# Scaling softmax probabilities on VectorE instead of GpSimd, in a four-layer attention and mixture-of-experts kernel

## The edit

VectorE's `invert` becomes `normalise`: after the reciprocals it waits for its own semaphore and multiplies each of the eight tiles of the group by its column of reciprocals, in place, with one `tensor_scalar` per tile, and raises `probs_ready`. GpSimd's `normalise`, two `tensor_tensor` operations for the group, and its four calls in the list are gone. The order of VectorE's list is otherwise as it was.

```diff
-            def normalise(it, q):
-                pool.wait_ge(sem("rinv_ready"), 4 * it + q + 1)
-                r = rinv[:, q, :].rearrange("p (i t) -> p i t", t=2)
-                for t in range(2):
-                    a = probs[:, q, :, 0:P] if t == 0 else probs[:, q, :, P:3 * P]
-                    ins = G.tensor_tensor(a, a, r[:, :, t:t + 1].broadcast_to([P, 4, P * (t + 1)]), ALU.mult)
-                ins.then_inc(sem("probs_ready"), 1)
-
...
-                if old:
-                    normalise(it - 1, 3)
...
-                if now:
-                    normalise(it, 0)
...
                 if now:
-                    normalise(it, 1)
                     low_piece(it)
...
-                if now:
-                    normalise(it, 2)
...
-            def invert(it, q):
+            def normalise(it, q):
                 dve.wait_ge(sem("exp_done"), 4 * it + q + 1)
                 V.reciprocal(rinv[:, q, :], rowsum[:, q, :]).then_inc(sem("rinv_ready"), 1)
+                dve.wait_ge(sem("rinv_ready"), 4 * it + q + 1)
+                for k in range(8):
+                    a = probs[:, q, k // 2, 0:P] if k % 2 == 0 else probs[:, q, k // 2, P:3 * P]
+                    ins = V.tensor_scalar(a, a, rinv[:, q, k:k + 1], None, ALU.mult)
+                ins.then_inc(sem("probs_ready"), 1)
...
                 if old:
-                    invert(it - 1, 3)
+                    normalise(it - 1, 3)
...
                     mask_and_max(it, 1)
-                    invert(it, 0)
+                    normalise(it, 0)
...
                     mask_and_max(it, 2)
-                    invert(it, 1)
+                    normalise(it, 1)
...
                     mask_and_max(it, 3)
-                    invert(it, 2)
+                    normalise(it, 2)
```

## The computation

```python
def _attention(x, wq, wk, wv, wo, cos, sin, causal_bias):
    q = q * c + _rot_half(q) * sn
    k = k * c + _rot_half(k) * sn
    scores = jnp.einsum('bhqd,bhkd->bhqk', q, k) / jnp.sqrt(jnp.asarray(HD, x.dtype))
    scores = scores + causal_bias
    attn = jax.nn.softmax(scores, axis=-1)
    out = jnp.einsum('bhqk,bhkd->bhqd', attn, v)
    return out.transpose(0, 2, 1, 3).reshape(b, s, NH * HD) @ wo

for l in range(4):
    x = jnp.clip(x + _attention(_rms(x, ln1_w[l]), ...), -100.0, 100.0)
    x = jnp.clip(x + _moe(_rms(x, ln2_w[l]), ...), -100.0, 100.0)   # 2 of 8 experts per row
```

## Where the time went without the edit

| | before |
|---|---|
| time, median of 3 runs | 3220.04 us (3198.13 to 3229.98) |
| the profiled execution | 3212.85 us, span 3210.6 us |
| TensorE (PE) busy | 2579.9 us, 80% |
| VectorE (DVE) busy | 2366.5 us, 74% |
| ScalarE (ACT) busy | 1975.3 us, 62% |
| GpSimd (POOL) busy | 1874.9 us, 58% |
| chain that ended last | PE 54%, DVE 17%, ACT 15%, issue 5%, POOL 5% |
| mean granted TensorE clock | 0.922 of full speed |

### One profiled run, no edit

How to read it: one execution, slowest core, us unless ns; L and a number is a source line. 1 busy time by engine, 2 the same in 40 slices (tenths; PEclk the granted TensorE clock), 3 DMA queues, 4 the chain that set the end, 5 groups by cost and what they waited for, 6 DMA issues and landing times.

```text
span 3210.6 us, 66694 instructions
## 1 busy us (share of the span) xinstructions
PE 2579.9 (80%) x20342; PEld 2078.5 (65%) x20342; DVE 2366.5 (74%) x8711; ACT 1975.3 (62%) x7055; POOL 1874.9 (58%) x1701
## 2 busy tenths in 40 slices
PE   3277777998888888898888888888888978988772
PEld 2256656777667766677667767776667767776652
DVE  8887788886777776777777776787777777777443
ACT  2066656767667766676666766766667766776420
POOL 1156665556766676666666665666566656665423
PEclk7589999999999999999899999999999999999865
DMA  9522214764555535653555524543445434452664
GB/s 356 210 76 83 83 60 145 234 203 141 190 194 194 188 102 173 209 185 130 178 186 195 185 86 146 180 165 115 146 157 181 146 106 155 159 175 76 214 226 133
DMA packets 295873, 518.81 MB, mean 162 GB/s; under 512 B 40736, under 2 KB 166224, under 8 KB 295136
## 3 DMA queue, kind: packets, MB, share of 16 engines
q1 hardware_dynamic: 279136, 480.97, 43.9%
q0 software_dynamic: 16384, 33.59, 3.5%
HBM read 323.79 MB, written 106.73 MB: 134 GB/s over the span
## 4 chain that ended last, share of the span: by engine, by line
PE 54%; DVE 17%; ACT 15%; issue 5%; POOL 5%; SPq 2%; another core or an unknown queue 1%; DMA 1%; POOLq 0%; DVEq 0%; ACTq 0%
PE psum L849 9%; ACT arena L1125 7%; PE psum L867 7%; PE psum L926 5%; PE psum L824 5%; ACT arena L1133 3%; PE psum L976 3%; PE psum L869 3%; PE psum L906 3%; PE psum L908 2%; PE psum L907 2%; PE psum L977 2%; PE psum L978 2%; PE psum L1002 2%; PE psum L1001 2%
## 5 line engine op out<-in xcount | busy, mean ns | idle before, releaser
L1125 ACT ACTIVATE arena<-arena 128x128 f32<-128x128 f32 (+1 forms) x2048 | 902.6, 446 | 110.3 <-DVE arena L1728 109.9
L1389 POOL TENSOR_TENSOR arena<-arena 128x512 f32<-128x512 f32 (+1 forms) x512 | 746.7, 1479 | 181.9 <-DVE arena L1733 181.9
L1404 POOL TENSOR_TENSOR arena<-arena 128x512 f32<-128x512 f32 x320 | 402.2, 1284 | 576.7 <-DMA arena<-arena 576.6
L1133 ACT COPY arena<-psum 128x384 f32<-128x384 f32 x1024 | 448.5, 482 | 324.2 <-PE psum L849 296.9
L849 PE MATMUL psum<-arena 128*128 128x128 f32 x3072 | 471.7, 290 | 201.1 <-ACT arena L1133 164.6
L849 PEld LDWEIGHTS psum<-arena 128*128 128x128 f32 x3072 | 342.1, 145 | 314.2 <-ACT arena L1133 224.2
L824 PE MATMUL psum<-arena 64*128 64x128 f32 (+1 forms) x4096 | 428.3, 345 | 50.8 <-DVE arena L1724 34.2
L1724 DVE CUSTOM_DVE_ANT_0 arena<-psum,arena 128x256 f32<-128x256 f32 x1024 | 429.8, 420 | 0.0
L1703 DVE TENSOR_TENSOR arena<-psum,arena 128x512 f32<-128x512 f32 x640 | 393.2, 679 | 2.8 <-PE psum L908 2.6
L1125 ACT ACTIVATION_READ_ACCUMULATOR arena<-arena 128x1 f32 x2048 | 389.7, 190 | 0.0
L867 PE MATMUL psum<-arena 128*64 128x256 f32 x2048 | 346.0, 418 | 54.1 <-DVE xT_lo L1835 28.6
(11 more groups left out here) (210 smaller groups left out, 5602.4 us busy)
## 6 DMA issues: line engine op xcount, KB each, us to landing
gu<-gu_kept SPq DMA_DIRECT2D x320, 512.0 KB
wd<-wd_kept SPq DMA_DIRECT2D x320, 256.0 KB
arena<-arena SPq DMA_DIRECT2D x128, 384.0 KB, 3.0
arena<-arena SPq DMA_DIRECT2D x128, 256.0 KB
arena<-rows_in SPq DMA_DIRECT2D x320, 64.0 KB
rows_out<-arena SPq DMA_DIRECT2D x320, 64.0 KB
rows_in<-arena SPq DMA_DIRECT2D x34, 512.0 KB, 7.7
rows_out<-arena SPq DMA_DIRECT2D x34, 512.0 KB, 12.9
```

What stands on the lines that cost most here:

```text
L1125: ins = A.activation(a, a, ACT.Exp, bias=negmax[:, q, k:k + 1], accum_out=rowsum[:, q, k:k + 1])
L1133: A.copy(probsT[:, 4 * (q % 2) + i, :], psum[:, t_bank(key), 0:3 * P]).then_inc(sem("t_free"), 1)
L1389: ins = G.tensor_tensor(a, a, r[:, :, t:t + 1].broadcast_to([P, 4, P * (t + 1)]), ALU.mult)
L1404: G.tensor_tensor(keys_and_queries(it, u), keys_and_queries(it, u), turned_part[:, u, :], ALU.add) \
```

## On the chip

The kernel now needs 13.3% more time.

The changed kernel takes 3642.41 us (3634.78 to 3658.98, ten runs) against 3216.56 us before (3198.13 to 3229.98, ten runs): a ratio of 1.133, 95% interval 1.130 to 1.136. It is 426 us slower; 3385 was forecast, with a range to 3560. The profiled execution took 3648.77 us, its span is 3646.5 us.

The account below looks back on a forecast made before the run. VectorE's in-line work was to add 500 us net, partly absorbed by its idle time, with TensorE waiting for VectorE more often. About a third reaches the end: 3220 + 165 = 3385 us, range 3260 to 3560.

Parts of the forecast that it names:

- What the removal of GpSimd's scaling buys: GpSimd's 746.7 us of scaling lies almost all beside the path; removing it buys at most a few tens of microseconds.
- Relief for VectorE's small operations: VectorE operations that sit out a GpSimd operation get some relief; one negation of maxima took 1.22 us, neighbours 0.15 to 0.2.
- The amount added: Scaling in line on VectorE: 2.2 us a call, 556 us for 256 calls, put at 500 us net.
- About a third of it reaches the end: Of 500 us net added on VectorE, 165 us lengthens the kernel; VectorE's idle time per step falls from 12.5 to 5 us.
- 2 us at each of four places: In each step, low parts, gates and rotations that TensorE needs come 2 us later at each of four places.

## Review

### Why the prediction missed

The forecast was right that the kernel becomes slower and why VectorE decides it, but it gave 3385 us (3260 to 3560) where 3642 was measured. The main cause is VectorE's added work in its fixed list, of which seven tenths reach the end: without any scaling the kernel took 3178 us, with VectorE's scaling 3642, that is 464 us for 653 us more of VectorE's busy time (2245.8 to 2898.4). The forecast had a third.

- **What the removal of GpSimd's scaling buys: right.** It was put at a few tens of microseconds. The kernel without any scaling took 3178 us against 3217 with the scaling on GpSimd.
- **Relief for VectorE's small operations: wrong in its example.** The forecast expected that the negation of the maxima, which had taken 1.22 us in one place, would no longer be held up. But it was held up by GpSimd's rotation adds, which stay. Its 256 operations went from 79.9 to 102.8 us, and with the adds cut to an eighth of their columns in the kernel before they took 45.2. Relief came elsewhere: the combinations of the experts' rows, with two inputs in SBUF, fell from 128.6 to 58.6 us.
- **The amount added: near, partly by luck.** 500 us net was the forecast, and VectorE's busy time rose by 532. The scaling itself, put at 556 with its operations end to end, took 662.9, and VectorE's other operations 131 us less, a relief that the forecast had not sized. A call of eight operations with GpSimd idle took 1.92 us, so 256 would take 491; the rest is hold-up, 3.85 us in a call beside GpSimd's rotation adds. The forecast had named such hold-ups without a size for them.
- **"About a third of it reaches the end", 165 us: this step failed.** It assumed that the 12.5 us of idle time in each step would take up the other two thirds. Seven tenths reached the end. With only half of the scaling's operations the kernel took 3403 us, 225 more than without any, so the first half alone cost more than was forecast for the whole. VectorE's idle time fell only from 844 to 748 us. The waits suggest why: much of that idle time is the length of round trips over TensorE and ScalarE that begin behind VectorE's own work, so added work moves them along; no run shows this by itself. Where the scaling stood, the low parts and gates of the experts came later; they free the PSUM banks of the value products, and TensorE waited 133.9 us for the low parts instead of 28.6, and 66.7 us for the gates instead of 0.2. The forecast had named this delay, 2 us at each of four places, but made it too cheap.
- **Parts of the cost, in per cent of the kernel before.** From 1.3% under it (no scaling) to 13.3% over it are 14.6 points. With the scalings in front of VectorE's long waits the kernel was 8.4% over; with the rotation adds cut to 64 of 512 columns, 7.7%; with both, 4.1%; with the adds cut and no scaling, 2.6% under. So the bare work, in the better order and with the adds cut, is 6.7 points (4.1 + 2.6), the order with the adds cut 3.6 (7.7 - 4.1), and the hold-ups by the adds 4.3 (13.3 - 7.7, less the 1.3 that the cut gives without scaling). Most of these runs were timed once, so each part is good to about a point. The 3.6 are not order alone: the move also took the scalings out of the way of GpSimd's subtractions for the low parts of the weights, and with the adds cut they fell from 535.1 to 498.8 us. The bare work alone, about 215 us for 499 us of operations, is 43%. In the order of the change, with the adds cut, it was 10.3 points, about 330 us for 519 us more of VectorE's busy time, or 64%: the forecast third was too low even without the adds' hold-ups. Order and hold-ups make the other half of the cost, and the forecast had named both without giving them their size.
- **TensorE's clock: not in the forecast.** In the steady stretch the granted clock fell from 0.96 to 0.89 of full speed, and the same 20342 matmuls took 2778.3 us instead of 2579.9. How much of those 198 us reaches the end wasn't separated: no run here keeps the clock while VectorE holds TensorE back.

On the hold-ups the Trainium skill says in "SBUF — State Buffer", section "Who interferes with whom", that a VectorE operation in a two-port mode (one that takes the port pair it shares with GpSimd), which `tensor_scalar` can enter, and a GpSimd operation exclude each other for the whole instruction, whichever comes first, and that a VectorE operation with two SBUF inputs collides with a GpSimd one that reads SBUF. The trace agrees with both on VectorE's side: 3.85 against 1.92 us for a call of the scaling, 710 against 346 ns for a combination. GpSimd's side doesn't show: its 320 rotation adds took 402.6 us beside VectorE's scaling and 402.2 us before.

### What to carry to other kernels

Idle time of an engine with a fixed list is not slack until a trace shows what ends each wait: if the awaited work begins behind the engine's own, added work moves the wait along. Before work is put into such a list, look at what stands behind it there and which buffers that work frees; with the same scalings in front of VectorE's own long waits the kernel was 8.4% over the one before instead of 13.3%. When work moves from GpSimd to VectorE, cost the new operations beside what GpSimd still does, since taking its largest job away doesn't end the hold-ups.

### What the runs showed of the hardware

- A VectorE operation on eight columns can lose as much to a GpSimd operation as a larger one: in the changed kernel the negation takes 171 ns at the least and 1712 ns at the most, one operation of the scaling 267 and 1860. The longest negation, beside GpSimd's subtraction for the low parts of the weights, which ends at 889.59:

```profile
887.90 1.71 DVE L1713 TENSOR_SCALAR arena<-arena 128x8 f32<-128x8 f32 x1
...
887.77 1.82 POOL L1389 TENSOR_TENSOR w_lo<-arena,w_hi 128x768 fp32r<-128x768 f32 x1 [2.19 <-ACT w_hi L1200]
```

- A wait can cost TensorE more than its length. Windows of the changed kernel's trace (busy us and count of TensorE's matmuls, its weight loads, VectorE, ScalarE and GpSimd; the last three columns are the granted clock, the DMA share and GB/s):

```profile
2011.00:2016.00 5.00, 4.52 (x49) 3.47 (x49) 4.90 (x11) 2.63 (x9) 0.00 (x0) 1.00 0.89 297
2023.90:2026.70 2.80, 2.73 (x16) 1.66 (x16) 0.61 (x2) 1.09 (x6) 2.19 (x3) 0.50 0.14 47
```

In the first stretch the clock is 1.00, the 2.4 GHz level, and four value products took 0.65 us. The second begins after TensorE had waited 1.95 and then 3.01 us; the clock is 0.50, the 1.2 GHz level, and the same four took 1.12 us.
